# One block, single waits and an early flag in a fused decoder, attention and expert kernel

**Trace summary.** One profiled execution on the slowest core, in us unless ns is written; L12 is line 12 of the kernel. 1 busy time (PEld: TensorE's weight loads), 2 busy tenths in 40 slices (PEclk: granted clock), 3 DMA queues, 4 the chain that ended last, 5 costly groups with the idle time before them and its releaser, 6 DMA issues. The chain is left out here.

```text
span 505.0 us, 14335 instructions
## 1 busy us (share of the span) xinstructions
PE 463.1 (92%) x5430; PEld 400.6 (79%) x5430; DVE 360.1 (71%) x1028; ACT 267.4 (53%) x714; POOL 227.3 (45%) x342
## 2 busy tenths in 40 slices
PE   0899999999999999939899898999999999899997
PEld 0777896788778876929898787888888988689997
DVE  4286668566856685547788778998899987584644
ACT  3367756775777577613334455655555564432221
POOL 1393149315821682133599431749889511220000
PEclk9899999999999999969999999999999999999999
DMA  7800120102019000012202431040220000000000
GB/s 221 298 3 2 38 70 17 32 11 83 3 42 388 11 3 2 1 51 94 69 3 70 137 126 65 2 132 1 67 68 1 2 2 1 1 2 1 12 0 12
DMA packets 10031, 27.07 MB, mean 54 GB/s; under 512 B 1425, under 2 KB 4838, under 8 KB 9702
## 3 DMA queue, kind: packets, MB, share of 16 engines
q1 hardware_dynamic: 9958, 26.09, 15.4%
HBM read 25.82 MB, written 0.26 MB: 52 GB/s over the span
## 5 line engine op out<-in xcount | busy, mean ns | idle before, releaser
L893 POOL TENSOR_TENSOR rstd<-ss,par 128x1 f32<-128x1 f32 x52 | 28.6, 551 | 103.0 <-ACT sq L729 103.0
L749 ACT ACTIVATE pr<-sd 128x512 f32<-128x512 f32 x56 | 34.6, 627 | 6.0 <-DVE sd L802 5.6
L1264 POOL TENSOR_TENSOR xh<-xh,rsx 128x512 f32<-128x512 f32 (+1 forms) x32 | 29.8, 930 | 4.6
L1781 POOL TENSOR_TENSOR rstd<-mv,par 128x1 f32<-128x1 f32 x21 | 5.3, 250 | 57.6 <-DVE mv L1616 48.0
L1260 POOL TENSOR_TENSOR xh<-cx,mvx 128x512 f32<-128x512 f32 (+1 forms) x32 | 30.8, 962 | 0.7
L733 ACT ACTIVATE h<-y,rstd 128x128 f32<-128x128 f32 x48 | 19.2, 400 | 9.8 <-POOL rstd L893 9.3
L1239 DVE BATCH_NORM_STATS2 stx<-cx 128x6 f32<-128x128 f32 x104 | 22.7, 275 | 0.7 <-DMA cx<-ctx_in 0.7
L887 POOL TENSOR_TENSOR kblk<-qk,cf 128x512 f32<-128x512 f32 x20 | 20.9, 1043 | 0.9
L879 POOL TENSOR_TENSOR qk<-rope 128x256 f32<-128x256 f32 x20 | 14.5, 726 | 13.7 <-DVE rope L786 13.6
L1249 POOL TENSOR_TENSOR rsx<-rsx,par 128x13 f32<-128x13 f32 x8 | 20.1, 2516 | 0.6
L729 ACT ACTIVATE sq<-y 128x129 f32<-128x129 f32 x52 | 15.9, 307 | 8.4 <-DVE y L833 6.7
(11 more groups left out here) (566 smaller groups left out, 1522.8 us busy)
## 6 DMA issues: line engine op xcount, KB each, us to landing
cx<-ctx_in SPq DMA_DIRECT2D x13, 768.0 KB
we<-we_in SPq DMA_DIRECT2D x8, 514.0 KB, 8.7
wc<-wc_in SPq DMA_DIRECT2D x4, 768.5 KB, 5.9
wa<-wa_in SPq DMA_DIRECT2D x5, 387.0 KB, 3.0
wb<-wb_in SPq DMA_DIRECT2D x4, 256.5 KB, 4.1
uvT<-uvT_in SPq DMA_DIRECT2D x1, 1024.0 KB, 4.8
uv<-uv_in SPq DMA_DIRECT2D x1, 1024.0 KB, 6.8
cx<-ctx_in SPq DMA_DIRECT2D x13, 32.5 KB
```

Of the source, the lines that this page charges most:

```text
L749: nc.scalar.activation(pr[:, t, at:at + 512], sd[:, t, at:at + 512], ACT.Exp).then_inc(s[piece], 1)
L893: nc.gpsimd.tensor_tensor(rstd[:, t:t + 1], ss[:, t:t + 1], par[:, 1:2], ALU.pow).then_inc(s[piece], 1)
L1264: nc.gpsimd.tensor_tensor(part, part, rsx[:, b, tiles].unsqueeze(2).to_broadcast(shape), ALU.mult).then_inc(xm["c_normed"], 1)
```

**Old kernel.**

- median of the timed runs: 509.67 us
- the profiled execution: 507.16 us, span 505.0 us
- TensorE busy: 463.1 us (92%)
- VectorE busy: 360.1 us (71%)
- ScalarE busy: 267.4 us (53%)
- GpSimd busy: 227.3 us (45%)
- 0 to 12.5 us: TensorE 0.01 busy, VectorE 5.58, ScalarE 4.54, 222 GB/s
- 220 to 232 us: TensorE 7.76 busy, granted clock 0.61
- 256 to 400 us: TensorE 135.88 of 144.00 busy, VectorE 126.21, GpSimd 96.31

**Task.**

```python
x = jax.random.normal(..., (8, 64, 128))
ctx_1024                      # (8, 1601, 128)
itok_BxS_0_255 = jax.random.randint(..., (8, 64), 0, 32)
...
j = jnp.arange(S)
allowed = (j[None, None, :] <= seg_ids[:, :, None]) & (j[None, None, :] > seg_ids[:, :, None] - LOOKBACK)
cross_bias = jnp.where(allowed, 0.0, NEG)[:, None]
for l in range(N_LAYERS):                       # 4 layers
    h = rmsnorm(x, n1[l])
    ...                                         # self attention, 16 heads of 8, rope, causal
    x = x + o
    h2 = rmsnorm(x, n2[l])
    ...                                         # cross attention, cross_bias
    x = x + oc
    h3 = rmsnorm(x, n3[l])
    x = x + jax.nn.silu(h3 @ Wg[l].T) * (h3 @ Wu[l].T) @ Wd[l].T
return rmsnorm(x, nf)
```

**Patch.** The three blocks become one. Every engine runs its part of the opening, waits for the semaphore `flag_set`, loads the flag and branches, and after the layers goes on with its queue of the last part without a barrier. Where the barriers had ordered accesses, there are waits for single pieces (`y_ready`, `cf_loaded`, `cmask_set`, `zeroed`, `y2`, `y3`). The token numbers are loaded ahead of x. ScalarE tests them: it sums `relu(seg - 31)` and `relu(-seg)` over the 512 numbers, and VectorE compares both sums with 0.5, in place of a maximum and a minimum on VectorE. The memory input and its weights are loaded ahead of the constants, and ScalarE copies the memory before it zeroes blocks. PSUM banks are now assigned over the layers and the last part together. All four tiles are normalized (`z_`) in the layers' queues. Buffers `unat` trade places, `th` and `qh` share two alternating buffers, and some semaphores are merged (`top_diag` into `top_row`, `c_center` into a step counter). SyncE starts the loads of the last part when `z_moments` has come for all tiles. All places in `AT`, `YAT` and `YWAY` have new numbers, with all pieces of the last part sorted behind all pieces of the layers (`JOIN`). The tables are left out below:

```diff
+JOIN = 2141178.39
+
+
+class Joint:
+
+
+    def __init__(self):
+        self.queue = {e: sorted([(w, 0, l, t, p) for w, l, t, p in FAST.queue[e]] + [(JOIN + w, 1, i, g, p) for w, i, g, p in LAST.queue[e]])
+                      for e in AT}
+        self.first = {e: 1 + max(n for n, z in enumerate(q) if z[1] == 0) for e, q in self.queue.items()}
+        FAST.bank, LAST.bank = {}, {}
         free, last = [float("-inf")] * 8, [()] * 8
-        for _, i, g, p in self.queue["PE"]:
-            n = next((n for n in YBANKS if p in YBANKS[n]), 0)
-            if n and (p, g) not in [("sum_ctx", k) for k in range(1, 4)]:
+        for _, kind, i, j, p in self.queue["PE"]:
+            holds = (HOLDS, YBANKS)[kind]
+            n = next((n for n in holds if p in holds[n]), 0)
+            if n and (kind, p, j) not in [(1, "sum_ctx", k) for k in range(1, 4)]:
                 k = min(range(0, 8, n), key=lambda k: max(free[k:k + n]))
-                ends = [(f, i, x_final(f, g)) for f in YBANKS[n][p]]
-                self.bank[p, i, g] = k, n, sorted({e for b in range(k, k + n) for e in last[b]})
-                free[k:k + n] = [max(x_late(*e) for e in ends)] * n
+                ends = [(kind, f, i, x_final(f, j) if kind else j) for f in holds[n][p]]
+                (FAST, LAST)[kind].bank[p, i, j] = k, n, sorted({e for b in range(k, k + n) for e in last[b]})
+                free[k:k + n] = [max(JOIN + x_late(*e[1:]) if kind else late(*e[1:]) for e in ends)] * n
                 last[k:k + n] = [tuple(ends)] * n
 
 
-LAST = CrossOrder()
+JOINT = Joint()
+KEPT = "hT3 hidden y3".split()
...
+        def sp_opening(sp):
+            sp.dma_start(segr[:], seg_in.to_broadcast([P, B * L])).then_inc(s["seg_loaded"], 16)
             sp.dma_start(x[:], x_in.rearrange("(t p) d -> p t d", p=P)).then_inc(s["x_loaded"], 16)
-            sp.dma_start(segr[:], seg_in.to_broadcast([P, B * L])).then_inc(s["seg_loaded"], 16)
-            sp.dma_start(segq[:], segq_in).then_inc(s["seg_loaded"], 16)
+            sp.dma_start(memT[:], memT_in).then_inc(s["mem_loaded"], 16)
+            load_b(sp, 0)
             sp.dma_start(cf[:], cf_in).then_inc(s["cf_loaded"], 16)
-            sp.dma_start(memT[:], memT_in).then_inc(s["mem_loaded"], 16)
             load_a(sp, 0)
-            load_b(sp, 0)
             sp.dma_start(trig[:], trig_in).then_inc(s["trig_loaded"], 16)
             sp.dma_start(cb[:], cb_in).then_inc(s["trig_loaded"], 16)
             sp.dma_start(nf[:], nf_in.to_broadcast([P, D])).then_inc(s["trig_loaded"], 16)
             load_c(sp, 0)
 
-        @block.gpsimd
-        def _(pool):
+        def pool_opening(pool):
             pool.wait_ge(s["par_set"], 1)
-            layernorm_pool(pool, 0)
-
-        @block.scalar
-        def _(act):
+            pool.wait_ge(s["ln_moments"], T)
+            nc.gpsimd.tensor_tensor(lg[:], mv[:, :, 1], par[:, 0:1].to_broadcast([P, T]), ALU.add).then_inc(s["ln_rstd"], 1)
+            pool.wait_ge(s["ln_rstd"], 1)
+            nc.gpsimd.tensor_tensor(rstd[:], lg[:], par[:, 1:2].to_broadcast([P, T]), ALU.pow).then_inc(s["ln_rstd"], 1)
+
+        def act_opening(act):
             nc.scalar.preload_act_table_set("exp_and_others")
             act.wait_ge(s["par_set"], 1)
+            act.wait_ge(s["seg_steps"], 1)
+            nc.scalar.activation(pr[0:1, 0, 0:B * L], segf[0:1, :], ACT.Relu, bias=par[0:1, 3:4], accum_out=seg1[:, 0:1]).then_inc(s["seg_steps"], 1)
+            nc.scalar.activation(pr[0:1, 1, 0:B * L], segf[0:1, :], ACT.Relu, scale=-1.0, accum_out=seg1[:, 1:2]).then_inc(s["seg_steps"], 1)
+            act.wait_ge(s["mem_loaded"], 16)
+            nc.scalar.copy(mem4[:], memT[:].unsqueeze(2).to_broadcast([P, B, 4, KF])).then_inc(s["zeroed"], 1)
             for blocks in (vblk[:].rearrange("p t b j a e -> p (t b j a e)"), vcblk[:].rearrange("p b g i e -> p (b g i e)")):
                 nc.scalar.activation(blocks, par[:, 2:3].to_broadcast([P, B * 4 * 4 * 9]), ACT.Copy, scale=0.0).then_inc(s["zeroed"], 1)
-            act.wait_ge(s["mem_loaded"], 16)
-            nc.scalar.copy(mem4[:], memT[:].unsqueeze(2).to_broadcast([P, B, 4, KF])).then_inc(s["zeroed"], 1)
-
-        @block.vector
-        def _(dve):
+
+        def dve_opening(dve):
+            nc.vector.memset(par[:, 0:1], 1e-5)
+            nc.vector.memset(par[:, 1:2], -0.5)
+            nc.vector.memset(par[:, 3:4], 1.0 - KF)
+            nc.vector.memset(par[:, 2:3], 1.0).then_inc(s["par_set"], 1)
             for name in sorted(set(gsem) - {"ctx_loaded"}):
                 dve.sem_inc(gsem[name], 1)
-            nc.vector.memset(par[:, 0:1], 1e-5)
-            nc.vector.memset(par[:, 1:2], -0.5)
-            nc.vector.memset(par[:, 2:3], 1.0).then_inc(s["par_set"], 1)
-            nc.vector.memset(y[:, :, D:D + 1], (RMS_EPS * D) ** 0.5)
+            nc.vector.memset(y[:, :, D:D + 1], (RMS_EPS * D) ** 0.5).then_inc(s["y_ready"], 1)
+            dve.wait_ge(s["seg_loaded"], 16)
+            nc.vector.tensor_copy(segf[:], segr[:]).then_inc(s["seg_steps"], 1)
             dve.wait_ge(s["x_loaded"], 16)
-            layernorm_dve(dve, 0, x, y)
-            dve.wait_ge(s["seg_loaded"], 32)
-            nc.vector.tensor_copy(segf[:], segr[:]).then_inc(s["seg_steps"], 1)
-            nc.vector.tensor_copy(seghi[:], segq[:]).then_inc(s["seg_steps"], 1)
-            dve.wait_ge(s["seg_steps"], 2)
-            nc.vector.tensor_reduce(seg1[:, 0:1], segf[0:1, :], AX, ALU.max).then_inc(s["seg_steps"], 1)
-            nc.vector.tensor_reduce(seg1[:, 1:2], segf[0:1, :], AX, ALU.min).then_inc(s["seg_steps"], 1)
-            dve.wait_ge(s["seg_steps"], 4)
-            nc.vector.tensor_scalar(seg1[:, 2:3], seg1[:, 0:1], float(KF), None, ALU.is_lt).then_inc(s["seg_steps"], 1)
-            nc.vector.tensor_scalar(seg1[:, 3:4], seg1[:, 1:2], 0.0, None, ALU.is_ge).then_inc(s["seg_steps"], 1)
-            dve.wait_ge(s["seg_steps"], 6)
-            nc.vector.tensor_tensor(flag[:], seg1[:, 2:3], seg1[:, 3:4], ALU.mult)
-            nc.vector.tensor_scalar(seglo[:], seghi[:], float(LOOKBACK), None, ALU.subtract).then_inc(gsem["seg_low"], 1)
+            for t in range(T):
+                nc.vector.bn_stats(st[:, t, :], x[:, t, :]).then_inc(s["ln_stats"], 1)
+            dve.wait_ge(s["ln_stats"], T)
+            for t in range(T):
+                nc.vector.bn_aggr(mv[:, t, :], st[:, t, :]).then_inc(s["ln_moments"], 1)
+            dve.wait_ge(s["seg_steps"], 3)
+            nc.vector.tensor_scalar(seg1[:, 2:3], seg1[:, 0:1], 0.5, None, ALU.is_lt).then_inc(s["seg_steps"], 1)
+            nc.vector.tensor_scalar(seg1[:, 3:4], seg1[:, 1:2], 0.5, None, ALU.is_lt).then_inc(s["seg_steps"], 1)
+            dve.wait_ge(s["seg_steps"], 5)
+            nc.vector.tensor_tensor(flag[:], seg1[:, 2:3], seg1[:, 3:4], ALU.mult).then_inc(s["flag_set"], 1)
+            dve.wait_ge(s["ln_rstd"], 2)
+            for t in range(T):
+                nc.vector.tensor_scalar(y[:, t, 0:D], x[:, t, :], mv[:, t, 0:1], rstd[:, t:t + 1],
+                                        ALU.subtract, ALU.mult).then_inc(s["y_ready"], 1)
             dve.wait_ge(s["cf_loaded"], 16)
-            nc.vector.tensor_scalar(cmask[:], segf[:], jcol, NEG, ALU.is_lt, ALU.mult)
-            dve.wait_ge(s["zeroed"], 2)
+            nc.vector.tensor_scalar(cmask[:], segf[:], jcol, NEG, ALU.is_lt, ALU.mult).then_inc(s["cmask_set"], 1)
+            dve.wait_ge(s["zeroed"], 3)
             for a in range(2):
-                nc.vector.memset(vblk[64 * a:64 * a + 64, :, :, :, a, 8:9], 1.0)
+                nc.vector.memset(vblk[64 * a:64 * a + 64, :, :, :, a, 8:9], 1.0).then_inc(s["zeroed"], 1)
             for a in range(4):
-                nc.vector.memset(vcblk[32 * a:32 * a + 32, :, :, a, 8:9], 1.0)
-
-        block.__exit__(None, None, None)
-
+                nc.vector.memset(vcblk[32 * a:32 * a + 32, :, :, a, 8:9], 1.0).then_inc(s["zeroed"], 1)
 
...
-            for p, i, j in od.bank[piece, l, t][2]:
-                pe.wait_ge(s[p], one(i, j))
+            for kind, p, i, j in od.bank[piece, l, t][2]:
+                if kind:
+                    x_wait(pe, p, x_count(p, i, j))
+                else:
+                    pe.wait_ge(s[p], one(i, j))
...
         def either(eng, fast, whole):
 
+            eng.wait_ge(s["flag_set"], 1)
             few = eng.value_load(flag[0:1, 0:1], min_val=0, max_val=1)
             with eng.If(few == 1):
                 fast()
             with eng.Else():
                 whole()
-
...
         def x_take(pe, piece, i, g):
 
-            for p, j, k in LAST.bank[piece, i, g][2]:
-                pe.wait_ge(x_sem(p), x_count(p, j, k))
+            for kind, p, j, k in LAST.bank[piece, i, g][2]:
+                if kind:
+                    x_wait(pe, p, x_count(p, j, k))
+                else:
+                    pe.wait_ge(s[p if p in KEPT else "y2"], one(j, k))
             return x_held(piece, i, g)
...
         def x_sp(sp):
```

(125 more changed lines are left out.)

218 lines of the change are left out of this document (91 added, 127 removed).

**Outcome.** Faster: a run takes 1.6% less time than it did.

| | before | after |
|---|---|---|
| median, first series | 509.83 us | 500.48 us (499.64 to 501.34), ratio 0.9844 (0.9819 to 0.9870) |
| median, second series | 508.46 us | 501.61 us (498.13 to 503.08), ratio 0.9883 (0.9846 to 0.9920) |
| profiled execution | 507.16 us, span 505.0 | 499.64 us, span 497.5 |

The kernel became faster by 7 to 9 us, where 13.0 had been forecast; the first median lies near the upper end of the forecast range (491.0 to 501.5), the second just outside it. The longest mostly have the lowest granted clock: in the second series the shortest span of the changed kernel was 496.0 us at a clock of 0.990 and the longest 500.9 at 0.983. So what follows compares stretches inside traces, and uses medians only for what is larger than that.

The account below looks back on a forecast made before the run. The prediction took TensorE to bound the kernel. Its terms, 5.2 us at the opening and 7.8 at the junction, made 13.0, so 509.67 - 13.0 = 496.7; it predicted 496.5 us, range 491.0 to 501.5.

Parts of the forecast that it names:

- the opening: Start of the kernel: with the tokens loaded first, TensorE starts at about 7.3 instead of 12.49 us, about 5.2 us gained.
- TensorE limits the kernel: Whole kernel: TensorE is busy for 463.1 of 505.0 us, so the change pays only where it removes TensorE's idle time.
- the load of the tokens: Start of the kernel: with the tokens loaded first, the cast was estimated at 3.6 to 4.0 us.
- The steps from there to the flag: After the cast: two ScalarE passes with their sums by 5.7 us, three small VectorE operations by 6.2.
- The old queue follows unchanged, so about 5.2 us go.: After TensorE's start: memory matmuls, then the first tile, follow unchanged, so the whole 5.2 us is gained.
- The junction: Between layers and last part: VectorE takes the first projection after its last normalization, at 221.1 instead of 228.90, 7.8 us gained.
- Near full clock: After the layers: the first tile's transpose and projection follow at once on TensorE, near full clock; no separate size given.
- the junction's gain would be kept to the end: After the junction: all later work depends on it and moves with it, so its 7.8 us stay in the sum.
- The new order: Between 256 and 400 us: may give or take a few us in the 8.1 us that TensorE idles; nothing in the sum.

**Why the prediction was right in direction and too large.**

The main cause of the gain is less idle time of the limiting engine, TensorE (42 us before, 32 after). The largest part came from the rewritten last part, for which the forecast had nothing, while the opening and the missing barrier, forecast at 13.0 us together, were left with 4.3 us at the end of the second cross attention. In the profiled executions (505.0 to 497.5 us) the parts are, at their ends:

- Opening and layers: the layers' last matmul starts at 213.41 instead of 215.28 us, 1.9 us.
- The missing barrier: from that matmul to VectorE's last step of the second cross attention the changed kernel took 204.8 us, and 207.2 us with the barrier put back alone, 2.4 us. The medians don't show it: 500.48 us with the barrier, 500.48 and 501.61 without.
- The rest of the change, above all new orders and banks in the last part: the kernel before took 211.3 us for this stretch, and with the barrier in both it was 207.2, 4.1 us. This is a difference of two kernels; orders, banks and buffers were not varied one by one. 1.4 us of it is a stop of TensorE in a run of short matmuls at 243.83 us of the kernel before.
- After that step the changed kernel took 0.9 us longer. The sum is 1.9 + 2.4 + 4.1 - 0.9 = 7.5 us.

These parts are good to about 1 us: in four traces with the changed junction (the changed kernel twice, once with the layers' old order, once with x loaded first) the stretch took 204.2 to 205.3 us.

Point by point:

- TensorE limits the kernel, and its idle time is what can be won. Right: its idle time fell by 9.7 us up to 450 us of the span.
- The opening was to give 5.2 us and gave 3.9 at the first matmul. The term missed by the load of the tokens: I gave it the 2.85 us that x had taken in first place, and it took 4.3 us from issue to landing, so the cast began at 5.09 and not at 3.6 us. With x loaded first instead, the tokens still took 4.1 us. The steps from there to the flag (2.4 us against 2.6 estimated) and from the flag to TensorE (1.1 us) were right.
- "The old queue follows unchanged, so about 5.2 us go." It failed: of 3.9 us, 1.9 were left at the end of the layers. By the first layer's first `down` matmuls 1.1 us were gone (60.59 against 63.36 us), 0.6 of it because its first projection took 2.07 instead of 1.43 us. A second execution of the same kernel lost only 0.2 us up to there, had 1.93 us for that projection and ended its layers 0.95 us earlier. The three layers after that lost 0.3 us to the layers' new order; with the old order put back the steps from layer to layer were 48.6, 48.6 and 47.6 us, as in the kernel before, instead of 48.7, 48.7 and 47.8. The last 0.6 us went at the last matmul piece, which waited 1.07 us for VectorE instead of 0.51: in the new queue VectorE has pieces of the final norm and of the normalization of x between the steps that this matmul needs.
- The junction was to give 7.8 us: VectorE was to take the first projection at 221.1, right after its last normalization. This is the single step that failed most: it gave 4.8 us (222.21 instead of 228.90 us, with 1.9 of that from before the junction). VectorE was free at 218.54 us and then waited 3.66 us for TensorE, which had stood still for 2.9 us with its data ready. I had counted the barrier and not the jump over the general path, which the change keeps. With the general path left out this gap was gone (TensorE waited 0.8 us for data), and VectorE's last step of the second cross attention came 2.5 us earlier for the first of its eight parts, counted from the layers' last matmul. The kernel took 496.72 us then, 4.9 us less than the changed kernel beside it; that this is close to my 496.5 is luck, since the trace shows about 2.5 us, and 1.0 us of it after a drop of the clock that the other trace doesn't have. With the branches swapped the gap was gone too, and TensorE instead began 5.4 us later at the start.
- "Near full clock" was wrong too. The granted clock was 0.50 from 217.4 to 222 us, after the 2.9 us gap, and the 16 passes of the first projection took 3.75 us, as in the kernel before. With the branches swapped, without a gap and with the clock at full, they took 2.02 us. The gap is not the only thing that decides this: with the general path left out TensorE idled only 0.8 us there, and the passes still took 3.43 us.
- That the junction's gain would be kept to the end was also wrong. The run of short matmuls stalls for 1.9 us in the changed kernel and not at all with the barrier put back, and of the 4.2 us that VectorE is earlier without the barrier, 2.0 are left at the end of the second cross attention.
- The new order was to "give or take a few us" between 256 and 400 us, and I put nothing into the sum for it. TensorE's idle time from 260 to 400 us fell by 3.2 us, where VectorE's busy time rose from 122.3 to 126.3 us. With the barrier put back it was as low (4.9 us idle, against 8.1 in the kernel before), so this comes from the rest of the change.
- Against the forecast sum of 13.0 us the opening and the layers gave 3.3 us less and the junction 3.0 less, and what follows gave 0.8 more: 7.5 us. That the forecast said 496.5 us where the sum gave 496.7 had no reason.

The jump rests on six traces: gaps of 2.8 to 3.0 us in four with the far jump (the changed kernel twice, with the layers' old order, with x loaded first), and none with a near one or none (general path left out, branches swapped). The Trainium skill, "Runtime: NRT & Kernel Launch", section "Instruction fetch mechanics", says that a taken branch out of the window held breaks the sequential prefetch and has to wait for a fetch. The traces agree as far as they show it: instruction packets alone moved in the gap. But the 16 KB packet took about 1.0 of the 2.9 us, and what fills the rest was not found.

**What to carry to other kernels.**

Before you count on a barrier's removal, look at what else stands between the two sides: a long untaken branch costs the limiting engine time when it has to jump over it, here 2.9 us. Put such a jump where the engine waits anyway and the DMA queues are empty: at the start, among the loads, it cost 5.4 us, and the kernel with the branches swapped was not measurably faster (499.85 against 501.61 us, where executions of one kernel differ by 5 us). Placing the other path out of line was not tried. And follow the gain beyond the place where it is made: 4.2 us at the junction were 2.0 us two hundred microseconds later. Compare traces at such marks, too, before you believe a difference of medians: leaving out the general path took 4.9 us off the median, and 2.5 us at a mark in the trace.

**What the runs showed of the hardware.**

- A jump over the general path cost TensorE 2.8 to 3.0 us with the DMA at rest (four traces), and 5.4 us while loads moved 352 GB/s. The Trainium skill, "Advanced Engine Details and Errata", section "Control Flow Timing", has about 51 ns for an unconditional branch. With the general path left out nothing speaks against it (the next matmul started at 213.74 us, before the modelled end of the last one at 213.91); for the far jump the page and the traces differ, and the measurement decides.
- A run of 128 short matmuls, with their weight loads, stopped for 1.9 us after 113 of them while one 16 KB instruction packet came in. It stopped in five of the seven traces of the changed kernel and its variants (1.3 to 2.5 us), and a run of the same line stopped for 1.4 us in the kernel before. It ran through in 2.10 us where TensorE had stood idle for 7.5 us before, and also with the branches swapped, without a long idle time. That the stop is for the fetch is read from the packet and "issue"; no run isolated it.
- The granted clock can fall to 0.50 late in the kernel, with TensorE busy, in one execution and not in the next: from 405.9 to 409.3 us with the general path left out (about 1.5 us lost), and from 425.0 to 431.8 us with the barrier put back, where the rest of the kernel behind VectorE's last step of the second cross attention took 81.3 us instead of 79.3. The two traces of the changed kernel have no such drop. What sets it off was not found.
- The same 256 KB broadcast load took 4.1 to 4.3 us in the new opening and 3.1 us behind x in the kernel before. Why was not found.
